# A GRU's recurrent steps on TensorE: the input share in blocks of 16 steps, three injecting products, and a new order of the gates

**Profiler page.** One profiled execution on the slowest core, in us unless ns is written; L12 is line 12 of the kernel. 1 busy time (PEld: TensorE's weight loads), 2 busy tenths in 40 slices (PEclk: granted clock), 3 DMA queues, 4 the chain that ended last, 5 costly groups with the idle time before them and its releaser, 6 DMA issues.

```text
span 483.7 us, 18726 instructions; the slowest of 8 cores (473.2 to 483.7 us)
## 1 busy us (share of the span) xinstructions
PE 355.6 (74%) x8412; PEld 271.5 (56%) x8412; DVE 237.0 (49%) x991; ACT 150.8 (31%) x602; POOL 28.7 (6%) x42
## 2 busy tenths in 40 slices
PE   3055999777799999888887666666666666666664
PEld 2012434433679899787576555555555555555553
DVE  3464443654433334331455655555555555555554
ACT  1002235366323223412232332333323323323332
POOL 8200000000011001120000000000000000000000
PEclk9555557979999999998899999999999999999998
DMA  2423619996000000000000000000000000000000
GB/s 69 118 80 91 210 57 281 332 283 193 1 1 1 2 1 1 1 1 0 3 5 4 3 4 5 4 4 4 4 4 5 4 3 4 5 3 4 5 4 24
DMA packets 12294, 22.12 MB, mean 46 GB/s; under 512 B 2450, under 2 KB 9590, under 8 KB 11958
## 3 DMA queue, kind: packets, MB, share of 16 engines
q1 hardware_dynamic: 11904, 20.82, 14.0%
q10 hardware_dynamic: 310, 0.10, 0.1%
HBM read 19.43 MB, written 1.44 MB: 43 GB/s over the span
## 4 chain that ended last, share of the span: by engine, by line
DVE 19%; PE 19%; ACT 11%; issue 3%; DVEq 0%
PE ps L1739 18%; DVE work L1824 7%; ACT work L1788 5%; ACT work L1790 5%; DVE work L1833 5%; DVE work L1825 5%; DVE work L1827 2%; PE ps L1730 1%; PE ps L1779 0%; DVE gi L1809 0%; DVE work L1840 0%; PE ps L1736 0%; DVEq L1723 0%; DVE ps L1819 0%
## 5 line engine op out<-in xcount | busy, mean ns | idle before, releaser
L1739 PE MATMUL ps<-w_hh,work 128*2 128x128 f32 (+1 forms) x4096 | 108.0, 246 | 72.8 <-DVE work L1833 72.8
L1739 PEld LDWEIGHTS ps<-w_hh,work 128*2 128x2 f32 x4096 | 82.6, 85 | 98.1 <-DVE work L1833 96.5
L1739 PE MATMUL ps<-gi,ident 128*2 128x64 f32 (+1 forms) x3072 | 80.3, 237 | 0.8 <-DVE ps L1819 0.8
L1786 ACT ACTIVATE work<-work 128x4 f32<-128x4 f32 x128 | 26.5, 207 | 163.5 <-DVE work L1824 163.5
L1824 DVE STREAM_TRANSPOSE work<-ps 128x64 f32<-128x64 f32 x128 | 32.3, 252 | 68.2 <-PE ps L1739 68.0
L1739 PEld LDWEIGHTS ps<-gi,ident 128*2 128x2 f32 x3072 | 62.0, 85 | 2.4 <-DVE ps L1819 1.2
L1833 DVE TENSOR_TENSOR_SCAN work<-work 128x12 f32<-128x12 f32 x128 | 23.4, 183 | 35.2 <-ACT work L1790 35.2
L1822 DVE STREAM_TRANSPOSE work<-ps 128x64 f32<-128x64 f32 x128 | 35.9, 280 | 0.7 <-PE ps L1739 0.7
L1825 DVE STREAM_TRANSPOSE work<-ps 128x64 f32<-128x64 f32 x128 | 33.6, 262 | 0.0
L904 DVE TENSOR_REDUCE cols<-ps 128x2 f32<-128x512 f32 x32 | 21.2, 688 | 24.5 <-PE ps L401 24.0
L401 PE MATMUL ps<-ring 75*128 75x256 bf16 x64 | 18.5, 413 | 18.5 <-DMA ring<-k_scratch 17.2
(11 more groups left out here) (188 smaller groups left out, 417.1 us busy)
## 6 DMA issues: line engine op xcount, KB each, us to landing
big<-in_L_cond_qkv_w SPq DMA_DIRECT2D x1, 6144.0 KB, 24.4
ring<-in_L_cond_out_w SPq DMA_DIRECT2D x1, 2048.0 KB, 29.3
ring<-in_L_cond_ffn_w SPq DMA_DIRECT2D x2, 1024.0 KB, 23.0
cond_w<-in_L_cond_ada_w SPq DMA_DIRECT2D x1, 1536.0 KB, 6.9
ring<-q_scratch SPq DMA_DIRECT2D x4, 288.0 KB
ring<-k_scratch SPq DMA_DIRECT2D x4, 288.0 KB
k_scratch<-work SPq DMA_DIRECT2D x4, 192.0 KB, 6.3
w_qkv<-in_L_cond_W_qkv SPq DMA_DIRECT2D x1, 768.0 KB, 7.6
```

What stands on the lines that cost most here:

```text
L1739: return nc.tensor.matmul(m.ps[SLAB * j:SLAB * j + B, g + t % 2, 0:w.free_size()], state, w, tile_position=(0, SLAB * j), skip_group_check ...
L1786: nc.scalar.activation(rz.rearrange("p (c s) -> p c s", s=2)[:, :, 1], r_cols[:, 0:COLS], ACT.Sigmoid).then_inc(pair_s, 1)
```

**Starting point.**

- time, median of 3 runs: 485.9 us (485.22 to 486.24)
- span of the profiled execution, slowest core: 483.7 us (cores 473.2 to 483.7 us)
- PE (TensorE) busy: 355.6 us, 74%
- PEld (weight loads) busy: 271.5 us, 56%
- DVE (VectorE) busy: 237.0 us, 49%
- ACT (ScalarE) busy: 150.8 us, 31%
- POOL (GpSimd) busy: 28.7 us, 6%
- first product of the GRU phase: at 231.12 us of the span

**Reference program.**

```python
def _L3_cond_ref(initial_state, inputs, W_ih, W_hh, b_ih, b_hh):   # D = 256
    def cell(h, x):
        gi = x @ W_ih + b_ih
        gh = h @ W_hh + b_hh
        i_r, i_z, i_n = jnp.split(gi, 3, axis=-1)
        h_r, h_z, h_n = jnp.split(gh, 3, axis=-1)
        r = jax.nn.sigmoid(i_r + h_r)
        z = jax.nn.sigmoid(i_z + h_z)
        n = jnp.tanh(i_n + r * h_n)
        h_new = (1.0 - z) * n + z * h
        return (h_new, h_new)
    xs = jnp.swapaxes(inputs, 0, 1)
    _, hs = jax.lax.scan(cell, initial_state, xs)
    return jnp.swapaxes(hs, 0, 1)
...
x = x + _L3_cond_ref(cond_2048, x, ...)      # x: (16, 128, 256) float32
```

**Modification.** The input share is computed in 8 blocks of 16 steps, each laid out over the partitions as the steps need it: quarter `j` of the units on partitions `32 j` to `32 j + 31`, which are the block's 16 steps times 2 batch rows. So one product with 98 columns of the identity copies one gate's share of a step for all four quarters, and a step has three such products in place of twelve. The product with `W_hh` is three of 64 columns in place of one of 128 and one of 64, in the order reset, candidate, update gate, each with its own semaphore, and VectorE turns all three as they come; ahead of the update gate TensorE also waits for the turn of the candidate's input share, which now lies in the same bank. Block 0 is computed ahead of the first step, and block `c + 1` in steps 1 to 4 of block `c`, with its biases added by VectorE in steps 6 and 7. The bias loads become 8 smaller ones.

```diff
 QUADS = 4
 UNITS = D // QUADS
-HALVES = B
-STEPS = N // HALVES
 SLAB = 32
+STEPS = SLAB // B
+BLOCKS = N // STEPS
 
...
-        m.gi_bias = sb("gi_bias", [P, 2, 3 * D])
+        m.gi_bias = sb("gi_bias", [P, 2, 3 * UNITS])
         m.cond_w = sb("cond_w", [P, KT * 8 * D])
-        m.gi = sb("gi", [P, HALVES, 4 * D])
+        m.gi = sb("gi", [P, BLOCKS, 4 * UNITS])
...
-            pool.wait_ge(m.gru_loaded, 16 * 7)
-            nc.gpsimd.tensor_tensor(m.gi_bias[:, 0, 0:2 * D], m.gi_bias[:, 0, 0:2 * D], m.gi_bias[:, 1, 0:2 * D], ALU.add)
-            nc.gpsimd.tensor_copy(m.gi[:].rearrange("p h (j g f) -> p h j g f", j=QUADS, g=4)[:, :, :, 1],
-                                  m.gi_bias[:, 1, 2 * D:].rearrange("p (j f) -> p j f", j=QUADS).unsqueeze(1).broadcast_to([P, HALVES, QUADS, UNITS]))
+            pool.wait_ge(m.gru_loaded, 16 * GRU_LOADS)
+            nc.gpsimd.tensor_tensor(m.gi_bias[:, 0, 0:2 * UNITS], m.gi_bias[:, 0, 0:2 * UNITS], m.gi_bias[:, 1, 0:2 * UNITS], ALU.add)
+            nc.gpsimd.tensor_copy(m.gi[:].rearrange("p c (g f) -> p c g f", g=4)[:, :, 1],
+                                  m.gi_bias[:, 1, 2 * UNITS:].unsqueeze(1).broadcast_to([P, BLOCKS, UNITS]))
...
-        nc.scalar.activation(m.x3T[:].rearrange("p k (h b t) -> p b k h t", h=HALVES, b=B)[:, c],
-                             bank(s.X3B, 0, D).rearrange("p (k h t) -> p k h t", k=KT, h=HALVES), ACT.Copy).then_inc(s.x3T_s, 1)
+        nc.scalar.activation(m.x3T[:].rearrange("p k (t b) -> p b k t", b=B)[:, c],
+                             bank(s.X3B, 0, D).rearrange("p (k t) -> p k t", k=KT), ACT.Copy).then_inc(s.x3T_s, 1)
...
+GRU_LOADS = 3 * QUADS + 1
+
+
 def load_gru(sp, a, m):
 
     for j in range(QUADS):
         sp.dma_start(m.w_hh[SLAB * j:SLAB * (j + 1)],
                      a["L3_cond_W_hh"][UNITS * j:UNITS * (j + 1)].rearrange("(k u) n -> u k n", u=SLAB)).then_inc(m.gru_loaded, 16)
-    bih, bhh = a["L3_cond_b_ih"], a["L3_cond_b_hh"]
-    sp.dma_start(m.gi_bias[:, 0], bih.unsqueeze(0).broadcast_to([P, 3 * D])).then_inc(m.gru_loaded, 16)
-    sp.dma_start(m.gi_bias[:, 1], bhh.unsqueeze(0).broadcast_to([P, 3 * D])).then_inc(m.gru_loaded, 16)
+    for i, bias in enumerate((a["L3_cond_b_ih"], a["L3_cond_b_hh"])):
+        quads = bias.rearrange("(g j f) -> j g f", g=3, j=QUADS)
+        for j in range(QUADS):
+            sp.dma_start(m.gi_bias[SLAB * j:SLAB * (j + 1), i].rearrange("p (g f) -> p g f", g=3),
+                         quads[j].unsqueeze(0).broadcast_to([SLAB, 3, UNITS])).then_inc(m.gru_loaded, 16)
...
-    gi = m.gi[:].rearrange("p h (j g f) -> p h j g f", j=QUADS, g=4)
-    x3T = m.x3T[:].rearrange("p k (h n) -> p k h n", h=HALVES)
+    gi = m.gi[:].rearrange("p c (g f) -> p c g f", g=4)
...
-    RH, Z, NI, GI, LATER = 0, 2, 4, 4, 6
-    GATES = ((0, 2 * D), (2 * D, 3 * D))
-    PIECES = 3 * D // P
-    piece = lambda i: m.ps[:, LATER + i // 4, i % 4 * P:(i % 4 + 1) * P]
+    names = ("gru_bias gru_block_ps gru_gi gru_zeroed gru_first gru_injected gru_r_ps gru_h_ps gru_z_ps gru_ni_turned "
+             "gru_r_turned gru_z_turned gru_n_and_z gru_r_and_hidden gru_npre gru_state gru_back_ps gru_summed gru_stored").split()
+    (bias_s, block_ps, gi_s, zeroed, set_s, injected, r_ps, h_ps, z_ps, ni_turned,
+     r_turned, z_turned, nz_s, pair_s, npre_s, state_s, back_ps, summed, stored) = [sem(x) for x in names]
+
+    R, HID, Z, GI = 0, 2, 4, 6
+    PARTS = (slice(0, UNITS), slice(UNITS, 3 * UNITS))
+    REACH = SLAB * (QUADS - 1) + B
     bank = lambda g, t: m.ps[:, g + t % 2, 0:UNITS]
-    hidden = lambda t: m.ps[:, RH + t % 2, UNITS:2 * UNITS]
+    added = lambda t: m.ps[:, Z + t % 2, UNITS:2 * UNITS]
 
     spread = lambda v: v.rearrange("p (c k) -> p k c", k=KT)
     half = lambda s: halves.rearrange("p (c k s) -> p k c s", k=KT, s=2)[:, :, :, s]
 
     w_quads = m.w_hh[:].rearrange("p k (g j f) -> p k j g f", g=3, j=QUADS)
-    w_rh, w_z = w_quads[:, :, :, 0:3:2], w_quads[:, :, :, 1]
+    w_r, w_z, w_h = w_quads[:, :, :, 0], w_quads[:, :, :, 1], w_quads[:, :, :, 2]
+    w_in = m.w_ih[:].rearrange("p k (g j f) -> p k j g f", g=3, j=QUADS)
 
     triples = lambda t: states[:, STRIDE * (t + 1):STRIDE * (t + 1) + 3 * COLS]
     triple = lambda t: triples(t).rearrange("p (c s) -> p c s", s=3)
@@ -1723,60 +1727,63 @@
     with nc.Block() as block:
         @block.tensor
         def _(pe):
-            pe.wait_ge(m.dma_w[1], 16)
-
-            for c, (lo, hi) in enumerate(GATES):
-                for k in range(KT):
-                    mm = nc.tensor.matmul(m.ps[:, GI + c, 0:hi - lo], x3T[:, k, 0], m.w_ih[:, k, lo:hi], start=(k == 0), stop=(k == KT - 1))
-                mm.then_inc(gi_ps, 1)
-
-            def later_share(i):
-
-                i, k = divmod(i, KT)
-                nc.tensor.matmul(piece(i), x3T[:, k, 1], m.w_ih[:, k, i * P:(i + 1) * P], start=(k == 0), stop=(k == KT - 1)).then_inc(later_ps, 1)
+            def block_share(c, part, k):
+
+                gates = (slice(0, 1), slice(1, 3))[part]
+                for j in range(QUADS):
+                    mm = nc.tensor.matmul(m.ps[SLAB * j:SLAB * (j + 1), GI + c % 2, PARTS[part]], m.x3T[:, k, SLAB * c:SLAB * (c + 1)],
+                                          w_in[:, k, j, gates], start=(k == 0), stop=(k == KT - 1),
+                                          tile_position=(0, SLAB * j), skip_group_check=True)
+                if k == KT - 1:
+                    mm.then_inc(block_ps, 1)
+
+            def inject(t):
+
+                c, at = divmod(t, STEPS)
+                if at == 0:
+                    pe.wait_ge(gi_s, 2 * (c + 1))
+                for g, f in ((R, slice(0, 1)), (HID, slice(1, 2)), (Z, slice(2, 4))):
+                    mm = nc.tensor.matmul(m.ps[0:REACH, g + t % 2, 0:gi[:, c, f].free_size()], m.ident[:, B * at:B * at + REACH],
+                                          gi[:, c, f], start=True, stop=False, skip_group_check=True)
+                mm.then_inc(injected, 1)
 
             def product(g, t, j, state, w, **flags):
                 return nc.tensor.matmul(m.ps[SLAB * j:SLAB * j + B, g + t % 2, 0:w.free_size()], state, w,
                                         tile_position=(0, SLAB * j), skip_group_check=True, **flags)
-
-            def inject(t):
-
-                h, at = divmod(t, STEPS)
-                if at == 0:
-                    pe.wait_ge(gi_s, 2 if h == 0 else 2 + PIECES)
-                if t >= 2:
-                    pe.wait_ge(z_turned, t - 1)
-                for g, f in ((RH, slice(0, 2)), (Z, 2), (NI, 3)):
-                    for j in range(QUADS):
-                        mm = product(g, t, j, m.ident[:, at::STEPS], gi[:, h, j, f], start=True, stop=(g == NI))
-                mm.then_inc(injected, 1)
 
             def gates(t):
                 if t > 0:
                     pe.wait_ge(state_s, t)
                 state = triple(t).rearrange("p (b k) s -> p k b s", k=KT)
-                for g, w_g, done in ((RH, w_rh, rn_ps), (Z, w_z, z_ps)):
+                for g, w_g, done in ((R, w_r, r_ps), (HID, w_h, h_ps), (Z, w_z, z_ps)):
+                    if g == Z:
+                        pe.wait_ge(ni_turned, t + 1)
                     for k in range(KT):
                         for j in range(QUADS):
                             mm = product(g, t, j, state[:, k, :, 1], w_g[:, k, j], start=False, stop=(k == KT - 1))
                     mm.then_inc(done, 1)
 
+            pe.wait_ge(m.dma_w[1], 16)
+            for part in range(2):
+                for k in range(KT):
+                    block_share(0, part, k)
             pe.wait_ge(zeroed, 1)
             pe.wait_ge(set_s, 1)
             inject(0)
             for t in range(N):
                 gates(t)
+                c, at = divmod(t, STEPS)
+                if c + 1 < BLOCKS and 1 <= at <= 4:
+                    block_share(c + 1, (at - 1) // KT, (at - 1) % KT)
                 if t + 1 < N:
                     inject(t + 1)
-                if t < KT * PIECES:
-                    later_share(t)
 
 
             pe.wait_ge(state_s, N)
             every = states.rearrange("p (t s) -> p t s", s=STRIDE)
             for b in range(B):
                 for k in range(KT):
-                    mm = nc.tensor.transpose(m.ps[:, RH + b, k * P:(k + 1) * P], every[:, 2:N + 2, 3 * (KT * b + k) + 1], m.ident[:])
+                    mm = nc.tensor.transpose(m.ps[:, R + b, k * P:(k + 1) * P], every[:, 2:N + 2, 3 * (KT * b + k) + 1], m.ident[:])
                 mm.then_inc(back_ps, 1)
 
         @block.scalar
@@ -1797,32 +1804,29 @@
             v.memset(z3, 0.0).then_inc(bias_s, 1)
             v.memset(states[:, 0:2 * STRIDE], 0.0).then_inc(bias_s, 1)
             dve.wait_ge(bias_s, 2)
-            dve.wait_ge(m.gru_loaded, 16 * 7)
+            dve.wait_ge(m.gru_loaded, 16 * GRU_LOADS)
             v.memset(z3.rearrange("p (c s) -> p c s", s=3)[:, :, 1], -1.0)
```

(45 more changed lines are left out.)

**Outcome.** Change in run time: -3.4%.

The changed kernel takes 471.12 us (median of 4 runs, 466.43 to 473.57) where the kernel before takes 486.07 us; the ratio is 0.9658 (95% interval 0.9596 to 0.9719). By the ratio that is 16.6 us of 485.9 us, against 14.4 us forecast. One of the four runs of each kernel (500.8 us before, 473.57 us after) was in a slower state that some executions fall into, and the ratio leaves it out. The profile of the changed kernel is that of its fastest run (466.43 us).

The account below looks back on a forecast made before the run. The prediction took the GRU's dependent steps, each a round trip of 1.90 us, as the bound: 485.9 - 11.5 (steps) - 3.5 (start) = 470.9 us, stated as 471.5 us, range 465.5 to 479 us.

Parts of the forecast that it names:

- TensorE works at 13.5 ns for a pass of 64 columns: GRU step, recurrent product: with four column groups, reset ready after 0.42 us, candidate 0.63 us, update gate 0.84 us.
- The last turn starts at 0.87 us into the step: GRU step, VectorE: last turn starts at about 0.87 us and ends at 1.08 to 1.12 us in place of 1.20 us.
- The tail: GRU step, second sigmoid, tanh, scan and waits after the last turn: stays at 0.70 us.
- The products that inject the input share: TensorE in each step: they and the block products fit into 0.62 us of idle time, so counted as nothing.
- The start of the phase gives 3.5 us: Ahead of the first step: 5.3 us from input product to first injection become about 1.8 us, giving 3.5 us.
- The way to the other side: TensorE instruction rate limits smaller products at 20 ns a pass: step about 2.1 us, time about 508 us; slower 0.05.
- 0.09 us a step: GRU's 128 steps: forecast gain from the earlier end of the last turn with an unchanged tail, 11.5 us in all.

**Why the kernel became faster, and where the prediction was right and wrong.**

The GRU's 128 steps depend on each other, so their time is 128 times the length of one round trip: TensorE multiplies the state with `W_hh`, VectorE turns the three results out of PSUM, and two sigmoids, a scan, the tanh and the scan that makes the new state follow. What shortened it is the split of reset gate and candidate into two products: the reset gate, which starts the rest of the step, is ready after 0.45 us of TensorE's time in place of 0.66 us, with the same number of columns in all. With the split taken back, and everything else of the change kept, the kernel took 486.17 us, 0.9988 of the time before (0.9973 to 1.0004), and a step took 1.90 us again, where the changed kernel has 1.78 us. The split only pays with the fewer injecting products beside it: with twelve of them in place of three it took 513.25 us (ratio 1.053). TensorE then has 72 passes a step (a pass is one weight load and one product), and it stopped again and again after each 128 passes, waiting for nothing that the profile shows; with 54 passes a step it shows no such pause.

- **TensorE works at 13.5 ns for a pass of 64 columns, so reset is ready at 0.42 us, the candidate at 0.63 us, the update gate at 0.84 us: right, as far as measured.** Measured were 0.45 us for the reset gate and 0.85 us for all 48 passes, and the first turn started at 0.47 us where it had started at 0.68 us. The end of the candidate can't be read by itself, as its turn waits behind the first one.
- **The last turn starts at 0.87 us into the step and ends at 1.08 to 1.12 us in place of 1.20 us: wrong.** It starts at 0.91 to 0.92 us and ends at about 1.17 us, which is a gain of 0.03 us, not of about 0.10 us. The turn takes 0.25 us where it took 0.21 us in a row of turns, and it starts 0.05 us later than forecast. With half of the update gate's product left out the turn started at 0.87 us and a step fell to 1.72 us: product and turns are nearly level as limits there.
- **The tail, from the end of the last turn to the next step, stays at 0.70 us: wrong, and this made up for the error before it, by luck.** It fell to 0.61 us. The chain of waits had named last turn, second sigmoid, tanh. What really held the tanh back was another branch of almost the same length: first turn, first sigmoid, scan. In the kernel before the first sigmoid ended at 352.03 us and the scan it feeds started at 352.06 us, 0.22 us after the last turn's start; the tanh came 0.19 us behind the second sigmoid. With that scan no longer waiting for the first sigmoid, and nothing else changed, the kernel before took 0.9869 of its time and a step 1.84 us in place of 1.90 us. An earlier reset gate takes the same wait away: in the changed kernel the tanh starts 0.11 us behind the second sigmoid. So the step got 0.12 us shorter where 0.09 us were forecast.
- **The products that inject the input share, and those of the blocks, fit into TensorE's idle time and cost nothing: right for the time, and tighter than thought.** The injection takes 0.81 us where it took 0.63 us, and leaves TensorE 0.19 us idle in a step where it was 0.62 us; the first steps with a block product at full clock took 1.78 to 1.80 us. The Trainium skill ("TensorEngine Tiling (Array Packing)", Key Properties) says that changing the tiling mode drains the engine. The traces agree with it: the whole-height injection starts 0.78 us into the step, that in column groups 0.67 us.
- **The start of the phase gives 3.5 us: the mechanism was right, but the size was read from a core at half clock, and most was given back.** The first injection came 1.66 us after the start of the input product in place of 5.30 us, a gain of 3.64 us. But in the kernel before, the granted clock of that core had fallen to 0.50, the level of 1.2 GHz, during the large input product, as on five of the eight cores; on the three that stayed at 1.00 the injection came after 3.60 us, which leaves 1.94 us to gain. In both kernels TensorE has idle gaps just there (busy for 0.88 of the 2 us ahead of the input product before, for 0.85 of the 2 us around its start after). In the changed kernel the clock fell on all eight cores, and the half clock now fell on the first two steps, which took 2.73 and 2.39 us on the profiled core (on three others the second step was back at 1.80 us). Up to the third step 1.45 us were left (8.09 us in place of 9.54 us). With throwaway products in those gaps the clock stayed at 1.00 on all cores and the same stretch took 6.02 us. Why three cores of the kernel before kept the full clock is not shown. The Trainium skill ("TensorE: Matmul & The Clock Gate", Part 1: The HAM clock gate) says that the clock has these two levels only and that an idle engine is put to the lower one; these rows agree.
- **The way to the other side, that TensorE takes instructions too slowly and a step takes 2.1 us: it did not come true, but it is real close by.** At 54 passes a step there is no such pause. At 72 passes, whether twelve injecting products or nine tiny added ones made them, TensorE stopped for up to 1.2 and 1.4 us between blocks of exactly 128 passes, and a step took 2.16 and 2.12 us. It is not a fixed cost of each pass, as the prediction had it, but a limit on blocks.

That 471.5 us was forecast and 471.12 us measured is thus in part luck, and better than the terms: 0.09 us a step was 0.12 us (11.5 us forecast, 15.0 us from the third step on in the two profiles), and 3.5 us at the start was 1.45 us.

**What to carry to other kernels.**

In a chain of small dependent steps, order and split the products by who waits first, and follow every branch that meets in a step, not just the one that the chain of waits shows: two branches may be 0.06 us apart, and the hidden one can add to a gain or eat it up. Count TensorE's instructions for each microsecond before you split products (here 128 passes took about 3.7 us on average once they ran short); take some out elsewhere if you add some. When a big product at the head of a phase is made small, look at the granted clock of the steps that follow, and before you forecast the gain, look at the clock at which the big product ran, on more than one core.

**What the runs showed of the hardware.**

- TensorE's instructions arrive in packets of 16 KB, 256 instructions, here 128 passes. With 72 passes in a step of 1.78 us (with twelve injecting products, or with nine tiny added ones) TensorE stood idle for 0.15 to 1.4 us between such blocks; the pauses came mostly 3.7 to 4.0 us apart. The changed kernel uses a block in about 4.1 us (56 passes a step with its block products, 1.79 us a step), so it lies close under that limit. Two of its steps, at and right behind a block product, took 1.84 and 1.91 us; whether that is the same limit is not shown. The Trainium skill ("Runtime: NRT & Kernel Launch", Instruction fetch mechanics) tells of the same blocks of 256 instructions and calls the cost of crossing one mostly hidden. The measurement decides: at 72 passes a step it was not hidden and cost 0.33 to 0.38 us a step.
- In four column groups, 48 passes of 64 columns started within 0.63 us (0.85 us less the 0.22 us of the last), 13 ns apart.
- The turn of the update gate's result (128x64 from PSUM) took 0.21 us in the kernel before, behind two other turns, and with half of its product left out, and 0.25 us in the changed kernel, where it started 0.06 us after the end of its product. The size alone doesn't give the time: the candidate's turn took 0.26 us before and 0.30 us after.
